# Hidden values stored as bf16 parts, and head and relation products on ScalarE in a four-layer graph kernel

**Profile.** One profiled execution on the slowest core, in us unless ns is written; L12 is line 12 of the kernel. 1 busy time (PEld: TensorE's weight loads), 2 busy tenths in 40 slices (PEclk: granted clock), 3 DMA queues, 4 the chain that ended last, 5 costly groups with the idle time before them and its releaser, 6 DMA issues. The chain is left out here.

```text
span 25873.9 us, 227827 instructions
## 1 busy us (share of the span) xinstructions
PE 13880.0 (54%) x54195; PEld 9670.8 (37%) x54196; DVE 16345.4 (63%) x35116; ACT 2885.7 (11%) x5132; POOL 13823.6 (53%) x13514
## 2 busy tenths in 40 slices
PE   0133345555555555566664333366666656666665
PEld 0133322222222222222223333355555545555555
DVE  8633358888888888766661111266666656666666
ACT  0000000000000000000000000022222212222222
POOL 0278877777777777455542666344343433343433
PEclk9999975555555555688885555555555555555555
DMA  2123210001101011211120111300000010000001
GB/s 73 27 49 50 49 28 14 15 15 15 15 15 15 14 15 15 19 22 22 22 19 11 23 23 23 24 20 20 20 20 20 20 20 19 20 21 20 21 20 19
DMA packets 1028126, 587.93 MB, mean 23 GB/s; under 512 B 848173, under 2 KB 859757, under 8 KB 1027467
## 3 DMA queue, kind: packets, MB, share of 16 engines
q0 software_dynamic: 394304, 386.64, 10.1%
q1 hardware_dynamic: 633288, 196.68, 4.0%
HBM read 479.48 MB, written 99.13 MB: 22 GB/s over the span
## 5 line engine op out<-in xcount | busy, mean ns | idle before, releaser
L733 PE MATMUL p_rad<-w_stack,hid_t 99*128 99x512 bf16 x6656 | 3075.3, 618 | 2230.7 <-DVEq L821 1176.0
L1340 POOL DMA_INDIRECT tail<-ball,h_idx x3328 | 3625.4, 1089 | 1029.6 <-issue 982.9
L1370 PE MATMUL h_head<-ball_nodes,hot_t 128*128 x6656 | 1686.4, 432 | 2453.4 <-issue 2295.3
L803 DVE TENSOR_REDUCE red<-prod 128x96 f32<-128x1536 f32 x1664 | 2897.9, 1742 | 3.5
L1338 POOL COPY h_idx<-dst_b 128x32 uint32 x104 | 25.9, 249 | 4642.2 <-DVEq L1644 4204.3
L1370 PEld LDWEIGHTS h_head<-ball_nodes,hot_t 128*128 128x128 f32 x6656 | 1482.4, 328 | 2644.8 <-issue 2644.8
L939 PE MATMUL l_sum<-outer,l_hot 128*128 128x512 f32 x3328 | 1859.0, 716 | 1058.9 <-issue 349.5
L733 PEld LDWEIGHTS p_rad<-w_stack,hid_t 99*128 99x128 bf16 x6656 | 739.4, 128 | 4202.9 <-issue 4200.0
L925 POOL DMA_INDIRECT l_xg<-x_tab,l_idx x1664 | 1582.4, 951 | 1360.4 <-DVE l_idx L990 730.5
L1091 POOL DMA_INDIRECT l_xg<-h_tab,l_idx x1664 | 1582.4, 951 | 1308.7 <-issue 518.5
L331 POOL DMA_INDIRECT rec_a<-rec,slot x1600 | 1947.5, 1217 | 510.9 <-issue 510.9
(11 more groups left out here) (354 smaller groups left out, 23154.8 us busy)
## 6 DMA issues: line engine op xcount, KB each, us to landing
tail<-ball,h_idx POOLq DMA_INDIRECT x3328
t<-in_type SPq DMA_DIRECT2D x100, 500.0 KB
rec_a<-fill SPq DMA_DIRECT2D x128, 312.0 KB, 3.5
l_rec<-rec_a SPq DMA_DIRECT2D x104, 384.0 KB, 3.3
l_xg<-in_x,l_idx POOLq DMA_INDIRECT x1664
l_xg<-x_tab,l_idx POOLq DMA_INDIRECT x1664
l_xg<-h_tab,l_idx POOLq DMA_INDIRECT x1664
rec_a<-rec,slot POOLq DMA_INDIRECT x1600
```

The lines of the kernel that those rows point to most:

```text
L733: ins = pe.matmul(p_rad[j % 2][:, h * 512:(h + 1) * 512], hid_t[j // 4 % 2][:, j % 4, i, :], w_stack[i][:, h * 512:(h + 1) * 512], start=( ...
L803: ch.step(dve.tensor_reduce(red[:, j, :], prod[j % 3][:, :, :], AX, ALU.add))
L1340: pool.indirect_dma_start(tg[q][:, j, :], None, table[:, :], bass.IndirectOffsetOnAxis(ap=idx[q][:, j:j + 1], axis=0)).then_inc(gathered[q ...
L1370: pe.matmul(p_head[k % 2][:, j, 0:T_USED], hot_t[k % 2][:, j, :], tab[:, bass.ds(chunk[2 * (k % 2) + m], 1), 0:T_USED], start=True, stop=True)
```

**Timings so far.**

- median of three executions: 25867.29 us
- profiled execution: 25875.71 us
- its span: 25873.9 us
- PE busy: 13880.0 us (54%)
- DVE (VectorE) busy: 16345.4 us (63%)
- ACT (ScalarE) busy: 2885.7 us (11%), 5132 instructions
- POOL (GpSimd) busy: 13823.6 us (53%)
- DMA, software queue: 386.64 MB, 10.1% of 16 engines' span
- DMA, hardware queue: 196.68 MB, 4.0%

**Computes.**

```python
radial = jax.nn.silu(edge_attr @ w1 + b1) @ w2 + b2          # layer 0, float32
msgs = _fc_tensor_product(node_attr[src], edge_sh, radial)
agg = jax.ops.segment_sum(msgs, dst, num_segments=N)
...
hyper_head = expmap0(head_emb)                                # layer 3, per hop
hyper_tail = expmap(tail_emb, hyper_head)
hyper_rel = expmap(rel_emb, hyper_head)
res = project(mobius_add(hyper_tail, hyper_rel))
res = logmap(res, hyper_head) + ricci * 1e-07
res = jax.nn.relu(res)
sums = jnp.zeros((n_entities, res.shape[-1]), res.dtype).at[head].add(res)
```

**Modification.** The scatter phase now stores six bf16 values in place of each float32 hidden value: three copies of the leading part, made by two ScalarE Silu instructions with a repeated input, and three of the rest, made by VectorE. A record grows from 48 to 112 words. The product phase transposes the stored parts directly; its GpSimd split goes, and the bias row becomes constant rows. In the hops ScalarE makes the head and relation products of each tile with a per-partition scale, 64 instructions per step between its quads 6 and 7; VectorE keeps the tail product and two sums per half, and its `tails` work moves behind the last request. The scratch memory for DMA descriptors is set to 8192.

```diff
-RA = 48
-R_SH, R_SRC, R_LANE, R_COEF = 32, 36, 37, 40
+HP = 3 * HID
+RA = HP + 16
+R_SH, R_SRC, R_LANE, R_COEF = HP, HP + 4, HP + 5, HP + 8
...
-                    act.activation(r4[:, :, :, 0:HID], p4[:, :, :, 0:HID], ACT.Silu).then_inc(acted, 1)
+                    act.activation(h4, p4[:, :, :, 0:HID], ACT.Silu).then_inc(acted, 1)
+                    for h in range(2):
+                        act.activation(b4[:, h, :, 0:3 * HID].rearrange("p c (k m) -> p c k m", k=3),
+                                       p4[:, h, :, 0:HID].unsqueeze(2).broadcast_to([EP, 8, 3, HID]), ACT.Silu).then_inc(acted, 1)
...
+                    dve.wait_ge(acted, 4 * b + 4 + 4 * SEED)
+                    ch.do(dve.tensor_tensor(rest[:, :, :], hid[q][:, :, :], part[:, :, 0, :], ALU.subtract))
+                    ch.do(dve.tensor_copy(part[:, :, 3, :], rest[:, :, :]))
+                    ch.step(dve.tensor_copy(part[:, :, 4, :], part[:, :, 3, :]))
+                    ch.step(dve.tensor_tensor(part[:, :, 5, :], rest[:, :, :], part[:, :, 3, :], ALU.subtract))
+                    ch.sync()
+                    dve.sem_inc(split, 1)
...
-                ch.do(pool.tensor_copy(s0[:, :, 0, :], hid))
-                ch.step(pool.tensor_tensor(h_rest[:, :, :], hid, s0[:, :, 0, :], ALU.subtract))
-                ch.step(pool.tensor_copy(s0[:, :, 1, :], s0[:, :, 0, :]))
-                ch.step(pool.tensor_copy(s0[:, :, 2, :], s0[:, :, 0, :]))
-                ch.sync()
-                ch.do(pool.tensor_copy(s1[:, :, 0, :], h_rest[:, :, :]))
-                ch.step(pool.tensor_tensor(s1[:, :, 2, :], h_rest[:, :, :], s1[:, :, 0, :], ALU.subtract))
-                ch.step(pool.tensor_copy(s1[:, :, 1, :], s1[:, :, 0, :]))
-                ch.sync()
-                pool.sem_inc(split_done, 1)
...
-                quads(6, 7)
+                quads(6)
+                hold(act, turn, asked, b * 7 + 5)
+                for j in range(W):
+                    act.activation(v1[:, j, :], hg[q][:, j, 0:D], ACT.Copy, scale=sc[:, 16, j:j + 1])
+                    ins = act.activation(v3[:, j, :], rg[q][:, j, 0:D], ACT.Copy, scale=sc[:, 19, j:j + 1])
+                    if j % BT == BT - 1:
+                        ins.then_inc(scaled, 1)
+                quads(7)
...
-                if left:
-                    tails(1 - q, it + q)
                 dve.wait_ge(told, b * 4 + 2)
...
+                dve.sem_inc(asked, 1)
                 big = [P, BT, D]
+                if left:
+                    tails(1 - q, it + q)
                 for half in range(2):
                     z = slice(half * BT, half * BT + BT)
-                    ch.step(tt(v1[:, z, :], h[:, z, 0:D], bc(sc[:, 16, z].unsqueeze(2), big), MUL_))
-                    for vec, c in ((t, 18), (r, 19)):
-                        ch.do(tt(v2[:, :, :], vec[:, z, 0:D], bc(sc[:, c, z].unsqueeze(2), big), MUL_))
-                        ch.do(tt(v1[:, z, :], v1[:, z, :], v2[:, :, :], ADD))
+                    ch.do(tt(v2[:, :, :], t[:, z, 0:D], bc(sc[:, 18, z].unsqueeze(2), big), MUL_))
+                    dve.wait_ge(scaled, b * 2 + (half + 1))
+                    ch.do(tt(v1[:, z, :], v1[:, z, :], v2[:, :, :], ADD))
+                    ch.do(tt(v1[:, z, :], v1[:, z, :], v3[:, z, :], ADD))
                     dve.sem_inc(asked, 1)
...
-    nc = _bacc.Bacc("TRN2", target_bir_lowering=False, num_devices=1)
+    nc = _bacc.Bacc("TRN2", target_bir_lowering=False, num_devices=1, dynamic_dma_scratch_size=8192)
```

More of the change, by code:

```diff
@@ L283, in scatter_phase @@
         rec = [sb(f"rec{q}", [EP, C, RA]) for q in range(2)]
+        hid = [sb(f"hid{q}", [EP, C, HID]) for q in range(2)]
+        rest = sb("hid_rest", [EP, C, HID])
         slot = [sb(f"slot{q}", [EP, C], U32) for q in range(2)]
@@ L301, in scatter_phase @@
         acted = sem("acted")
+        split = sem("split")
         turn = sem("s_turn")
@@ L326, in _ @@
                     b = it * 2 + q
-                    hold(pool, turn, typed, b + 1)
-                    hold(pool, turn, acted, 2 * b + 2 + 2 * SEED)
+                    hold(pool, turn, split, b + 1)
+                    hold(pool, turn, acted, 4 * b + 4 + 4 * SEED)
                     hold(pool, turn, sh_loaded[q], it * 16 + 16)
@@ L348, in _ @@
                     hold(pe, turn, in_loaded[q], it * 32 + 32)
-                    hold(pe, turn, acted, 2 * b + 2)
+                    hold(pe, turn, acted, 4 * b + 4)
                     for j in range(C):
@@ L362, in _ @@
         def _(act):
-            act.sem_inc(acted, 2 * SEED)
+            act.sem_inc(acted, 4 * SEED)
             with act.Fori(0, NBLK // 2) as it:
@@ L370, in _ @@
                     hold(act, turn, sent[q], it * (16 * C) + 16)
-                    act.activation(r4[:, :, :, 0:HID], p4[:, :, :, 0:HID], ACT.Silu).then_inc(acted, 1)
+                    h4 = hid[q][:, :, :].rearrange("p (h c) r -> p h c r", h=2)
+                    b4 = rec[q][:, :, 0:HP].bitcast(BF16).rearrange("p (h c) r -> p h c r", h=2)
+                    act.activation(h4, p4[:, :, :, 0:HID], ACT.Silu).then_inc(acted, 1)
+                    for h in range(2):
+                        act.activation(b4[:, h, :, 0:3 * HID].rearrange("p c (k m) -> p c k m", k=3),
+                                       p4[:, h, :, 0:HID].unsqueeze(2).broadcast_to([EP, 8, 3, HID]), ACT.Silu).then_inc(acted, 1)
                     act.activation(r4[:, :, :, R_COEF:RA], p4[:, :, :, HID:M_ALL], ACT.Copy).then_inc(acted, 1)
@@ L409, in _ @@
                     dve.sem_inc(hots, 1)
+                    part = rec[q][:, :, 0:HP].bitcast(BF16).rearrange("p c (k h) -> p c k h", k=6)
+                    dve.wait_ge(acted, 4 * b + 4 + 4 * SEED)
[5 more added lines that the diff above has]
+                    dve.sem_inc(split, 1)
                     ch.restart()
@@ L589, in product_phase @@
         w_stack = [sb(f"w_stack{k}", [3 * KH, COLS], BF16) for k in range(2)]
+        K3 = 3 * HID
         ident_b = sb("l0_ident_b", [P, P], BF16)
-        h_stack = [sb(f"h_stack{q}", [P, BT, 2, 3, KH], BF16) for q in range(2)]
-        h_rest = sb("h_rest", [P, BT, HID])
         rec = [sb(f"l0_rec{q}", [P, BT, RA]) for q in range(2)]
@@ L603, in product_phase @@
         msg = sb("msg", [P, BT, D])
-        p_turn = ps("l0_turn", [3 * KH, 4, 2, P], BF16)
+        p_turn = ps("l0_turn", [K3, 4, 2, P], BF16)
         p_rad = [ps(f"p_rad{q}", [P, COLS]) for q in range(2)]
@@ L609, in product_phase @@
         rcb_in, rcb_sent = [sem(f"rcb_in{q}") for q in range(2)], [sem(f"rcb_sent{q}") for q in range(2)]
-        turned, kept, rad_done, tile_done, msg_done, sum_done, rec_used, w_done, turn, chain_s, pc, feat_done, split_done, w_split, w_stacked, added = (
+        turned, kept, rad_done, tile_done, msg_done, sum_done, rec_used, w_done, turn, chain_s, pc, feat_done, w_split, w_stacked, added = (
             sem("l0_" + n) for n in ("turned", "kept", "rad_done", "tile_done", "msg_done", "sum_done",
-                                     "rec_used", "w_done", "turn", "chain", "pool_chain", "feat_done", "split_done", "w_split", "w_stacked", "added"))
+                                     "rec_used", "w_done", "turn", "chain", "pool_chain", "feat_done", "w_split", "w_stacked", "added"))
         block = ctx.enter_context(nc.Block())
@@ L622, in _ @@
                 for i, part in enumerate(parts):
-                    sp.dma_start(w_stack[k][i * KH:(i + 1) * KH, :], w_part[part][:, :]).then_inc(w_stacked, 16)
+                    sp.dma_start(w_stack[k][i * HID:(i + 1) * HID, :], w_part[part][0:HID, :]).then_inc(w_stacked, 16)
+                    sp.dma_start(w_stack[k][K3 + i:K3 + i + 1, :], w_part[part][HID:KH, :]).then_inc(w_stacked, 16)
             def load(it, q):
@@ L642, in _ @@
             ch = Chain(pool, pc)
-            for q in range(2):
-                ch.step(pool.memset(h_stack[q][:, :, 0, :, HID:KH], 1.0))
-                ch.step(pool.memset(h_stack[q][:, :, 1, :, HID:KH], 0.0))
-            ch.sync()
-            ch.restart()
             def one(it, q, scattering):
@@ L650, in one @@
                 hold(pool, turn, rec_in[q], it * 16 + 16)
-                hid, s0, s1 = rec[q][:, :, 0:HID], h_stack[q][:, :, 0, :, 0:HID], h_stack[q][:, :, 1, :, 0:HID]
-                ch.do(pool.tensor_copy(s0[:, :, 0, :], hid))
-                ch.step(pool.tensor_tensor(h_rest[:, :, :], hid, s0[:, :, 0, :], ALU.subtract))
-                ch.step(pool.tensor_copy(s0[:, :, 1, :], s0[:, :, 0, :]))
-                ch.step(pool.tensor_copy(s0[:, :, 2, :], s0[:, :, 0, :]))
-                ch.sync()
-                ch.do(pool.tensor_copy(s1[:, :, 0, :], h_rest[:, :, :]))
-                ch.step(pool.tensor_tensor(s1[:, :, 2, :], h_rest[:, :, :], s1[:, :, 0, :], ALU.subtract))
-                ch.step(pool.tensor_copy(s1[:, :, 1, :], s1[:, :, 0, :]))
-                ch.sync()
-                pool.sem_inc(split_done, 1)
```

(38 more changed lines are left out.)

**Estimate beforehand.** GpSimd was to pace the scatter, VectorE's feature wait to bound the product gain, and ScalarE's 64 instructions to lengthen each hop step: 25867 + 30 - 210 + 460 = 26147 us, predicted as 26150, range 25500 to 26650.

**After the run.** The edit cost 4.4% of the run time.

The changed kernel takes 26998.43 us (median of 8 runs, 26964.01 to 27034.0) against 25862.1 us before in the same comparison: 1.0439 times the time, 95% interval 1.0427 to 1.045. That is 1136 us slower.

The account below looks back on a forecast made before the run.

Parts of the forecast that it names:

- the spacing of 0.16 us: Hop step, ScalarE: each 64-column instruction follows the last after 0.16 us, so the 64 take 10.2 us.
- 4.4 us more per step: Hops: vectors ready near 22052.4 instead of 22047.96, 4.4 us later; 104 steps make 460 us more.
- the prediction's own sum: Hop step: relation copy ends at 22039.53, 64 instructions take 10.2 us, two sums of 1.23 us follow, ending near 22052.4.
- Product phase: 210 us less predicted: Product phase: VectorE's wait for features, 317.9 us, bounds the gain; two thirds expected back, 210 us less.
- Scatter phase: 30 us more predicted: Scatter phase: GpSimd sets the pace, added Silu and VectorE split fit beside it; 30 us allowed, larger fill included.
- The strongest way to the other side: Hops: small ScalarE instructions overlap better or waits shrink, step 3 us shorter, near 25375 us; faster by over 0.2%: 0.29.
- Its other half: Hops: ScalarE's long waits for picked rows shrink as the order shifts, the alternative route to a step 3 us shorter.
- the moved tails: Hop step, VectorE: moving the tails elsewhere only fills a wait; no time was added for it.

**Why the prediction was wrong.**

The prediction said 26150 us in a range of 25500 to 26650; the kernel took 26998.43 us. Its direction and its place, the hops, were right. Its size was not.

**The main cause.** In each of the 104 hop steps ScalarE now makes 64 products of 128x64, one per tile for head and relation, after it has copied quad 6 of the picked rows and before it may copy quad 7. VectorE, which took four products of 1.23 us from its own work, must wait for them, and everything that follows, the last sums, the heads, TensorE's 64 summing matmuls and the next gather of tails, starts from there. From VectorE's last scalars to ScalarE's second Relu a step took 22.61 us in the mean of 104, and 12.93 before: 9.68 us more, which is 1007 of the 1113 us. The 64 take 15.3 us, because each instruction begins 0.239 us after the one before. With four wide copies of the same elements in the same place (scales left out) they took 3.9 us, and the hops were 57 us longer than with the old hop code on the same chip. With half of the 64 handed back to VectorE the hops were 764 us shorter and the whole kernel took 1.0031 times the time of the kernel before. With the old hop code put back and the stored parts kept the ratio was 0.9936. So the loss is the count of small instructions in series, times their spacing.

**The step that failed: the spacing of 0.16 us.** The prediction let each of the 64 instructions follow the last after 0.16 us. It took this from a ScalarE instruction of 64 columns in the trace of the kernel before, a Sqrt with constant scale, and got 10.2 us for the 64. The new instructions carry a per-partition scale. The same 64 without that operand were 0.24 us long and 0.146 us apart, with it 0.33 us long and 0.239 apart, and the stretch from the last scalars to the second Relu was 16.69 us long without it and 22.61 with it. 64 x (0.239 - 0.16) is 5.1 us per step, 530 us in all, and the largest part of the 851 us between 26147 and 26998.

The Trainium skill (ScalarE: Activation LUTs, What ACT_TABLE_LOAD costs) states this: 186 ns plus 0.833 ns per column for an instruction with constant scale and bias, about 93 ns more for each per-partition operand, and an overlap of about 93 ns back to back. By it a scaled instruction of 64 columns takes 332 ns as an estimate and follows the one before by 239 ns. The trace agrees to the nanosecond: mean 332 ns, spacing 0.239 us.

**The rest of the step.** Predicted were 4.4 us more per step, measured 10.7. With the right spacing the prediction's own sum gives 9.5, and the first of the 64 starts 0.29 us behind the relation copy of quad 6, which it left out: 9.8 us, as in the step read. The other 1.2 us per step, about 125 us, stand elsewhere in the step and not behind the 64. Between the last Relu and the next Tanh a step grew from 27.51 to 28.17 us, but with the old hop code put back it was 28.19 as well. Between the Tanh and the first square root it grew from 33.83 to 34.40, but in the same changed kernel run again later it was 32.18.

**Product phase: 210 us less predicted, 94 less measured.** This term had its mechanism wrong too. The prediction took VectorE's wait for the features, 317.9 us, as the bound and expected two thirds of it back. VectorE's idle time ahead of the products rose instead, from 378.8 to 596.1 us. Most of the gain came from its idle time ahead of the message sums, which fell from 359.8 to 112.2 us, and why is open. Without the split, GpSimd is ready earlier than its records: their load goes out only after VectorE's message products release the buffer, and a block's wait for it rose from 6.0 to 13.0 us. In the block read the limit passed from GpSimd's own loop to a loop through VectorE, the load, the gather and the features. That the load moves 2.3 times the bytes cost little: the median from issue to landing went from 3.3 to 4.8 us. The 94 us belong to the first comparison: in six later traces with the same code in this phase it was 6777.6 to 6855.2 us long, against 6976.0 there and 7070.4 in the kernel before. With the old hop code put back and the stored parts kept, the whole kernel took 162 us less than the kernel before on its chip, near the 180 us that the prediction gave to products and scatter together; with no trace of the kernel before from that chip, that can't be split by phase.

**Scatter phase: 30 us more predicted, 43 measured.** GpSimd still sets the pace, at 25.0 us of busy and issue time a block in place of 24.6. The added Silu and split work fits beside it, and the fill, 728 KB in place of 312 per DMA, moved the first scatter only from 1064.4 to 1070.4 us.

**What the prediction left out.** The layers between the product phase and the hops grew by 47 us in the first comparison, to 6037.7 us, and the stretch behind the hops by 20. The first of these is not the change alone, as the same code took 5971.6 to 5980.1 us there in the later traces. Together with the hops (1113 against 460), the products (-94 against -210) and the scatter (43 against 30) this makes up the 851 us: 653 + 116 + 13 + 47 + 20 = 849.

**The strongest way to the other side**, that ScalarE's small instructions overlap better, was the wrong way round. They do overlap, by 0.093 us, but each is longer. Its other half, that ScalarE's waits for picked rows shrink, came in part: its idle time ahead of the head copies fell from 4142.1 to 3904.7 us over all hops, which did not make up for the 64. The prediction took the moved tails for neutral, and nothing speaks against it: with them back in their old place the ratio was 1.0347, against 1.0338 for the changed kernel on another chip, and the stretch from the last scalars to the second Relu was 22.61 us with both.

**Open.** The changed kernel was 4.4% slower in the first comparison and 3.4% in a later one on chip 11, its hops 10233 and 9999 us long. Nearly all of these 234 us stand between the Tanh and the first square root, 34.40 us a step against 32.18, where ScalarE has its long idle stretch while GpSimd gathers tails. The scaled instructions and the gathers last the same in both traces, and no run separates what lengthens that stretch. The chip of the first comparison is not on record, so it is not shown that the chip makes the difference. The lengths of the hops held against each other above come from one chip, or from the first comparison; only the verdict on the tails goes by ratios from two chips.

**What to carry to other kernels.**

Before work is moved to an idle engine, price it as count times spacing for the exact form of the instruction, operands included, and add it behind the point at which that engine is free: one wide VectorE product over 16 tiles took 1.23 us here, its 16 ScalarE pieces 3.8. An engine that was busy for 11% of the span can become the one that everybody waits for, when it serves several requests in a fixed order. And a phase paced by one engine's loop gives back only part of what is taken from it, as the next loop was already close behind.

**What the runs showed of the hardware.**

- A ScalarE copy of 128x64 float32 took 332 ns with a per-partition scale operand and about 240 ns without; back to back they started 0.239 and 0.146 us apart. Neither duration is the spacing.
- A copy of 128x1024 took 1.04 us, with the next one 0.95 to 0.98 us later. Per column that is a quarter of the cost of the scaled 64-column form (0.93 against 3.7 ns).
- The same kernel differed by 0.7 to 0.8% between the first comparison and the two chips of the experiments (25862.1, 25686.61 and 25659.3 us for the kernel before), and the changed one by 1.8% (26998.43 and 26526.7 us). Here the ratio moved by a full per cent with it, from 1.0439 to 1.0338.
- In both kernels ScalarE shows one long idle stretch in most hop steps while GpSimd issues the tail gather (20.86 us before, 21.35 after, in the steps read), put down to something outside the core. VectorE's small instructions stand 0.5 to 1.2 us apart in the same stretch and follow each other without a gap after it. Stretches of over 10 us ahead of a head copy make up 1879 us in the kernel before and 2002 in the changed one, but 1630 in the changed kernel run again. So the stretch is not of the change's making, yet its length differs by more than the hops of the two runs of the changed kernel do; no run here took it apart.
- GpSimd's three feature products of 128x256 per block, the same code in both kernels, took 1666 ns each before and 727 ns after (2000 to 8000 us). So GpSimd's busy time fell by 8.7 us per block, though the split had taken only 5.4; what shortened the products no run shows.
